# Another table of places for the pieces of a two-layer attention kernel

## The chip, the cores and the metric

The kernel runs on one core of a Trainium2 chip. The metric is the device time of one execution in microseconds (us), as the median of several runs. A core has TensorE (PE, matrix products), VectorE (DVE), ScalarE (ACT) and GpSimd (POOL), each with a queue of its own that it works through in order, and SyncE (SP), which here issues DMAs. An engine that reaches an instruction whose inputs are not ready stands still until a semaphore lets it go on.

## The reference

Two transformer layers run over `x` of 4 batches, 512 rows and 256 columns, with a context of 64 rows and 192 columns for each batch, in float32:

```python
def layer0(x, y, ...):                       # 16 heads of 16
    q = layernorm(x) @ Wq
    k, v = split(layernorm(y) @ Wkv)
    x = x + softmax(q k^T * scale) v @ Wproj + bproj
    return x + gelu(layernorm(x) @ W1 + b1) @ W2 + b2

def layer1(x, context, ...):                 # every weight through fake_quant_w
    x = cross_attn(ln1(x), ln1(x), q1, k1, v1, o1) + x      # self-attention
    x = cross_attn(ln2(x), context, q2, k2, v2, o2) + x
    a, gate = split(ln3(x) @ ff1)
    return (a * gelu(gate)) @ ff2 + x

def fake_quant_w(w):                         # 255 levels between min and max
    delta = (max(w) - min(w)) / 255
    zp = round(-min(w) / delta)
    return (clip(round(w / delta) + zp, 0, 255) - zp) * delta
```

## The kernel before

The work is cut into pieces, each for one engine, one step and one batch: about 770 for TensorE, 550 for VectorE, 520 for ScalarE, and fewer for the rest. `graph()` lists them with what each needs, its planned cost, the PSUM banks that it claims and frees, and the buffers that it takes and gives. The names used below: `xa` is the cross-attention of layer 0, `sa` and `xb` are the self-attention and cross-attention of layer 1; `a1`, `a3`, `b1`, `b2` and `b3` are the layer norms ahead of `xa`, of the feed-forward part of layer 0, of `sa`, of `xb` and of the feed-forward part of layer 1.

A layer norm is a chain over the engines. VectorE takes the statistics of four row blocks (`six` at L2123, `meanvar` at L2126), GpSimd makes `vareps` (L1598) and `rstd` (L1601), VectorE makes the normalised rows `rowz` (L2134), TensorE transposes these (L1724), ScalarE moves the transposes to `full_t` (L1969) and rounds them to `hiT` (L1975), and VectorE makes the remainder `loT` (L2140). Products then run once with `hiT` and once with `loT`. After `rowz`, GpSimd adds a row bias to `x` in place (L1619). Self-attention is two passes over the scores: TensorE computes them (L1759) and VectorE takes the maxima `negmax` (L2167); when a quarter of a batch is done, VectorE makes `neg_cols` of them (L2184, L2186) and TensorE transposes these (L1783); then TensorE computes the scores again with the maximum in the product (L1801), ScalarE takes the exponential `probs` (L2038), and TensorE multiplies by the values (`val`, L1839). In `xa` and `xb` the maxima are L2172, their pieces `neghl` L2200 and L2203, their transposes L1790, and the keys are a masked copy `kcb`, which GpSimd makes (L1626) of VectorE's `kc` (L2111). GpSimd also rounds the weights of layer 1 (L1637, L1641).

The order of the pieces is not written out in the code. The table `PLACE` has a number for every piece: by engine, then by the kind of piece and its batch, a tuple with one number for each piece of that kind. `places()` looks the numbers up, and `order()` goes through the graph with planned costs: again and again it takes, of the pieces whose inputs are there, the one with the lowest number that can have its banks and buffers, and sets it at the earliest planned time. Where a wait of TensorE is planned to be longer than a threshold, it puts filler products of `ident` with `ident` (L1672) into an open bank, as many as fit in a share of the wait:

```python
if eng == PE and start - engine[PE] > WARM_FROM:
    open_ = [(v, i) for i, v in enumerate(bank_at) if v is not None and v <= engine[PE]]
    if open_:
        out.append((start - 1e-6, PE, f"warm:{int((start - engine[PE]) * WARM_SHARE / WARM_TIME)}", len(out)))
```

The result is one list, `ORDER`. Each engine's queue is the part of it that belongs to the engine (`mine(eng)`), and the waits between the queues follow from the graph. A piece has the same planned cost whatever runs beside it on other engines.

Of the kernel before, what the change touches and what calls it, by code (L numbers as in the profile page):

```python
# [365 lines left out]
def order(tasks, place):  # L366
# [49 lines left out]
    while ready:  # L416
# [57 lines left out]
        for a in after[k]:  # L474
# [56 lines left out]
        ("exp:xb", 0): (1300, 1303),
        ("exp:xb", 1): (1345, 1351),
        ("exp:xb", 2): (1796, 1803),
        ("exp:xb", 3): (1868, 1869),
        ("ext", 0): (256, 894),
        ("gate", 0): (1394, 1398, 1414, 1421, 1428, 1432, 1444, 1451),
        ("gate", 1): (1476, 1479, 1503, 1510, 1514, 1540, 1553, 1565),
        ("gate", 2): (1885, 1901, 1914, 1926, 1932, 1937, 1951, 1960),
        ("gate", 3): (1974, 1976, 1985, 1992, 1999, 2011, 2018, 2025),
        ("k:sa", 0): (490, 489),  # L540
        ("k:sa", 1): (644, 774),
        ("k:sa", 2): (934, 972),
# [12 lines left out]
        ("lt:b1", 3): (1469, 1471),
        ("lt:b2", 0): (1162, 1186),
        ("lt:b2", 1): (1249, 1251),
        ("lt:b2", 2): (1709, 1718),
        ("lt:b2", 3): (1825, 1828),
        ("lt:b3", 0): (1376, 1379),  # L560
        ("lt:b3", 1): (1457, 1460),
        ("lt:b3", 2): (1876, 1880),
        ("lt:b3", 3): (1955, 1968),
        ("max:sa", 0): (537, 547, 549, 534, 567, 569, 561, 563, 584, 600, 620, 611, 613, 662, 668, 585, 633, 635,
            659, 670, 677, 650, 598, 648, 723, 717, 737, 698, 676, 695, 710, 731),
        ("max:sa", 1): (754, 772, 761, 781, 797, 747, 803, 793, 856, 864, 869, 834, 806, 862, 848, 850, 891, 873,
            822, 907, 948, 939, 954, 960, 991, 989, 1008, 994, 1002, 1010, 1014, 982),
# [1801 lines left out]
```

## Time and profile before

| | |
|---|---|
| median of 3 runs | 632.35 us (630.35 to 633.64) |
| the profiled execution | 633.86 us, its span 632.1 us |
| mean granted clock of TensorE | 0.986 |
| TensorE busy | 601.2 us (95%) |
| VectorE busy | 496.2 us (79%) |
| ScalarE busy | 394.6 us (62%) |
| GpSimd busy | 169.4 us (27%) |

Busy time is the time in which an engine had an instruction running; TensorE's includes the fillers. The chain of work that ended last is followed back from the last instruction, at each step to what released it, or to the instruction before it on its engine. In the timelines one row stands for a run of like instructions without a break; the time in brackets at its end is what the engine stood idle before it, and what released it. The granted clock is a share of TensorE's full speed.

### The profile page before, as it was taken

How to read it: one execution, taken by the hardware profiler on the slowest of the kernel's cores; microseconds unless marked ns; L12 is line 12 of the kernel's file. 1: busy time of each engine (PE TensorE's matmuls, PEld its weight loads, DVE VectorE, ACT ScalarE, POOL GpSimd, SP SyncE). 2: the span in 40 equal slices, each digit the busy share in tenths (PEclk: the TensorE clock that was granted, in tenths of full speed). 3: DMA queues.
4: the chain of work that ended last, by engine and by line, in shares of the span. 5: the costliest groups of instructions: out<-in, count | busy, mean ns of one | idle time of the engine just before them, and what ended most of it. 6: DMA issues, size and time to landing. Idle time of an engine off the chain costs nothing.

```text
span 632.1 us, 11969 instructions
## 1 busy us (share of the span) xinstructions
PE 601.2 (95%) x4394; PEld 427.1 (68%) x4394; DVE 496.2 (79%) x894; ACT 394.6 (62%) x543; POOL 169.4 (27%) x196
## 2 busy tenths in 40 slices
PE   6999899999999999999999999999999999999996
PEld 6878789788877764254434456788865535778885
DVE  6989985856679799998998876666699974676754
ACT  3764854565656648857776887655635587636542
POOL 4532628422180000027001089304000050211200
PEclk8999999999999999989999999999999889999999
DMA  7313000000381259503650000000462002000010
GB/s 246 134 30 119 8 2 1 13 1 12 122 235 29 75 143 276 149 2 124 179 105 3 4 3 3 1 1 2 150 202 52 5 2 68 2 2 1 1 34 34
DMA packets 21376, 40.68 MB, mean 64 GB/s; under 512 B 2656, under 2 KB 8448, under 8 KB 21056
## 3 DMA queue, kind: packets, MB, share of 16 engines
q1 hardware_dynamic: 21320, 39.91, 21.4%
q8 instruction: 37, 0.61, 0.4%
q14 instruction: 19, 0.16, 0.1%
HBM read 24.93 MB, written 14.97 MB: 63 GB/s over the span
## 4 chain that ended last, share of the span: by engine, by line
PE 66%; DVE 24%; issue 4%; ACT 2%; DMA 2%; POOL 1%; SPq 1%; DVEq 0%; POOLq 0%
PE banks L1654 26%; PE banks L1915 11%; DVE negmax L2167 10%; PE banks L1839 4%; PE banks L1774 3%; PE banks L1759 3%; PE banks L1801 3%; PE banks L1672 3%; DVE rowz L2134 3%; PE banks L1724 3%; PE banks L1865 2%; PE banks L1874 2%; DVE six L2123 2%; PE banks L1854 2%; PE banks L1816 1%
## 5 line engine op out<-in xcount | busy, mean ns | idle before, releaser
L2038 ACT ACTIVATE probs<-banks 128x1024 f32<-128x1024 f32 x160 | 156.2, 1026 | 40.4 <-PE banks L1801 28.1
L2167 DVE TENSOR_REDUCE negmax<-banks 128x2 f32<-128x1024 f32 x128 | 150.9, 1217 | 9.3 <-PE banks L1759 8.8
L1598 POOL TENSOR_SCALAR vareps<-meanvar 128x4 f32<-128x4 f32 x20 | 4.8, 241 | 279.4 <-DVE meanvar L2126 279.0
L1619 POOL TENSOR_TENSOR x<-x,rows 128x256 f32<-128x256 f32 x80 | 62.1, 813 | 52.4 <-DVE rowz L2134 52.4
L1839 PE MATMUL banks<-probs,vx 128*32 128x512 f32 x512 | 68.4, 612 | 0.1
L2248 DVE TENSOR_TENSOR hid_lo<-hid,hid_hi 128x512 fp32r<-128x512 f32 x64 | 45.2, 706 | 29.7 <-ACT hid_hi L2068 29.4
L1759 PE MATMUL banks<-k_stack,q_stack 48*128 48x512 f32 x256 | 54.8, 453 | 4.2 <-DVE negmax L2167 2.1
L1801 PEld LDWEIGHTS banks<-q_stack,k_stack 50*128 50x128 f32 x256 | 23.8, 184 | 51.7 <-issue 47.8
L1801 PE MATMUL banks<-q_stack,k_stack 50*128 50x512 f32 x256 | 54.8, 457 | 2.8 <-DVE negmax L2167 1.5
L2068 ACT CAST hid_hi<-hid 128x512 fp32r<-128x512 f32 x64 | 39.7, 620 | 25.6 <-DVE hid L2241 24.6
L1654 PE MATMUL banks<-hiT,wn_b 128*128 128x512 f32 x128 | 51.2, 400 | 0.6 <-DVE negmax L2167 0.6
L1654 PE MATMUL banks<-loT,wn_b 128*128 128x512 f32 x128 | 50.5, 395 | 0.0
L2172 DVE TENSOR_REDUCE negmax<-banks 128x16 f32<-128x1024 f32 x32 | 37.4, 1216 | 13.7 <-PE banks L1774 13.6
L2060 ACT ACTIVATE hid<-banks,vec 128x512 f32<-128x512 f32 x32 | 22.0, 689 | 40.5 <-PE banks L1654 40.3
L1759 PEld LDWEIGHTS banks<-k_stack,q_stack 48*128 48x128 f32 x256 | 24.0, 184 | 28.9 <-issue 25.8
L1969 ACT ACTIVATE full_t<-banks,vec 128x512 f32<-128x512 f32 x40 | 30.5, 776 | 19.6 <-PE banks L1724 19.5
L1672 PE MATMUL banks<-ident 128*128 128x128 f32 x270 | 40.0, 300 | 1.5 <-POOL ident L1586 1.5
L1672 PEld LDWEIGHTS banks<-ident 128*128 128x128 f32 x270 | 36.8, 212 | 6.2 <-issue 4.3
L2134 DVE TENSOR_SCALAR rowz<-x,meanvar,rstd 128x256 f32<-128x256 f32 x80 | 32.8, 472 | 8.6 <-POOL rstd L1601 6.9
L2063 ACT ACTIVATE hid<-banks,vec,qs 128x512 f32<-128x512 f32 x32 | 24.8, 776 | 23.5 <-PE banks L1654 23.5
L2140 DVE TENSOR_TENSOR loT<-full_t,hiT 128x512 fp32r<-128x512 f32 x40 | 31.6, 807 | 8.8 <-ACT hiT L1975 8.6
L1915 PE MATMUL banks<-w_mlp_hi,hid_hi 128*128 128x256 f32 x128 | 37.4, 292 | 0.0
(186 smaller groups left out, 1415.3 us busy)
## 6 DMA issues: line engine op xcount, KB each, us to landing
q_stack<-q_sa SPq DMA_DIRECT2D x32, 192.0 KB, 4.3
k_stack<-k_sa SPq DMA_DIRECT2D x32, 192.0 KB, 4.0
q_sa<-qx_rows SPq DMA_DIRECT2D x8, 512.0 KB, 2.8
k_sa<-k_parts SPq DMA_DIRECT2D x8, 512.0 KB, 3.3
raw1b<-in_w_dram SPq DMA_DIRECT2D x6, 512.0 KB, 5.3
x<-in_x_dram SPq DMA_DIRECT2D x4, 512.0 KB, 7.3
raw<-in_w_dram SPq DMA_DIRECT2D x2, 1024.0 KB, 9.8
raw1a<-in_w_dram SPq DMA_DIRECT2D x8, 256.0 KB, 3.0
```

The lines of the kernel that those rows point to most:

```text
L1619: nc.gpsimd.tensor_tensor(xs[b][:, t, :], xs[b][:, t, :], rows[:, r, :], ALU.add).then_inc(S(f"biased{b}"), 1)
L1654: last = nc.tensor.matmul(out_, lhs, rhs, start=(i == 0), stop=(i == len(pairs) - 1))
L1672: nc.tensor.matmul(o[:, 0:128], ident[:], ident[:], start=True, stop=True)
L1759: mm = nc.tensor.matmul(o[:, par, :], q_stack[b % 2][r:r + 3 * HD, hp, t * 128:t * 128 + 128], k_stack[b % 2][r:r + 3 * HD, hp, :], start= ...
L1801: mm = nc.tensor.matmul(o[:, par, :], k_stack[b % 2][r:r + 3 * HD + 2, hp, kt * 128:kt * 128 + 128], q_stack[b % 2][r:r + 3 * HD + 2, hp, ...
L1839: mm = nc.tensor.matmul(bank(pv)[VW * j:VW * j + VW, :], vx[b % 2][:, kt, h * VS:h * VS + VW], probs[:, (first + j) % NP, :], start=(kt == ...
L1915: mm = nc.tensor.matmul(o, a_, w_, start=(m == 0 and i == 0 and t % 2 == 0), stop=(m == M - 1 and i == len(ps_) - 1), skip_group_check=True)
L2038: nc.scalar.activation(probs[:, first % NP:first % NP + 2, :], o, ACT.Exp, scale=SCALE).then_inc(release((st, b)), 1)
L2068: nc.scalar.copy(hid_hi[:, m % 2, :], hid[work(LNS[int(name[-1])][-1], b)][:, m % 2, :]).then_inc(S("hid_hi"), 1)
L2134: nc.vector.tensor_scalar(rowz[w][:, t, :], xs[b][:, t, :], meanvar[b][:, t, 0:1], rstd[b][:, t:t + 1], ALU.subtract, ALU.mult).then_inc(S ...
L2167: nc.vector.tensor_reduce(negmax[b][:, t, c:c + 3:2], o, AX.X, ALU.max, negate=True).then_inc(release((st, b)), 1)
L2248: nc.vector.tensor_tensor(hid_lo[w][:, m % 2, :], hid[w][:, m % 2, :], hid_hi[:, m % 2, :], ALU.subtract).then_inc(S("hid_lo"), 1)
```

## The change

Only the numbers in `PLACE` are others. The graph, the planned costs, the buffers and the code that emits instructions are the same. The count of instructions is the same on VectorE (896), ScalarE (545), GpSimd (200) and SyncE (200); on TensorE it goes from 3877 to 3871, because the fillers go from 135 to 129. Some of the 642 changed lines:

```diff
 "pe":
-        ("lt:b2", 0): (1162, 1186),
+        ("lt:b2", 0): (1050, 1073),
-        ("q:xa", 0): (39, 40),
+        ("q:xa", 0): (53, 54),
...
 "dve":
-        ("ck:xa", 0): (43,),
+        ("ck:xa", 0): (40,),
-        ("lz:a1", 2): (47,),
+        ("lz:a1", 2): (35,),
...
 "pool":
-        ("ck:xb", 3): (1705,),
+        ("ck:xb", 3): (1625,),
-        ("lb:a1", 0): (80,),
+        ("lb:a1", 0): (110,),
-        ("lb:a1", 2): (79,),
+        ("lb:a1", 2): (182,),
-        ("ln:b2", 2): (1693,),
+        ("ln:b2", 2): (1682,),
```

Here `lt` are the transposes of `rowz`, `lz` is `rowz`, `ln` the statistics with `vareps` and `rstd`, `lb` the row bias, `ck` the keys (`kc` on VectorE, `kcb` on GpSimd), `q` the query products. Most milestones of a batch move by at most 10 places of some 770 on TensorE; the largest move is that of `lt:b2` of batch 0, 52 places earlier.

In the rows that follow the numbers behind names are those of buffers: `x0_49` to `x3_52` are the four batches of `x`, `meanvar0_98` to `meanvar3_101` and `rstd0_106` to `rstd3_109` go with them; `rowz`, `loT` and `kcb` are shared by batches in turn.

VectorE in the first 25 us, before: `kc`, from which GpSimd makes `kcb`, stands ahead of the `rowz` of batch 2.

```order
L2140 TENSOR_TENSOR loT2_148<-full_t2_149,hiT2_147 128x512 x2
L2111 TENSOR_TENSOR kc_75<-banks,kc_75 128x128
L2134 TENSOR_SCALAR rowz0_53<-x2_51,meanvar2_100,rstd2_108 128x256 x4
L2140 TENSOR_TENSOR loT1_67<-full_t1_68,hiT1_66 128x512 x2
L2090 TENSOR_TENSOR w_att_lo_134<-raw0_127,w_att_hi_133 128x512
```

The same place after the change:

```order
L2140 TENSOR_TENSOR loT2_148<-full_t2_149,hiT2_147 128x512 x2
L2134 TENSOR_SCALAR rowz0_53<-x2_51,meanvar2_100,rstd2_108 128x256 x4
L2111 TENSOR_TENSOR kc_75<-banks,kc_75 128x128
L2140 TENSOR_TENSOR loT1_67<-full_t1_68,hiT1_66 128x512
L2095 BN_STATS ctx_six_110<-ctx_rows1_93 128x6
```

The `rowz` of batch 2 and `kc` have changed places, and the instruction behind `kc` is now a `loT`.

GpSimd from the second context statistics (`ctx_mv`) on, at about 26 us, before:

```order
L1598 TENSOR_SCALAR ctx_mv_111<-ctx_mv_111 128x1
L1601 TENSOR_TENSOR ctx_mv_111<-ctx_mv_111,half_112 128x1
L1619 TENSOR_TENSOR x2_51<-x2_51,rows_89 128x256 x4
L1619 TENSOR_TENSOR x0_49<-x0_49,rows_89 128x256 x4
L1598 TENSOR_SCALAR ctx_mv_111<-ctx_mv_111 128x1
```

The same place after the change:

```order
L1598 TENSOR_SCALAR ctx_mv_111<-ctx_mv_111 128x1
L1601 TENSOR_TENSOR ctx_mv_111<-ctx_mv_111,half_112 128x1
L1598 TENSOR_SCALAR vareps3_105<-meanvar3_101 128x4
L1601 TENSOR_TENSOR rstd3_109<-vareps3_105,half_112 128x4
L1598 TENSOR_SCALAR ctx_mv_111<-ctx_mv_111 128x1
L1601 TENSOR_TENSOR ctx_mv_111<-ctx_mv_111,half_112 128x1
L1626 TENSOR_TENSOR kcb1_74<-kc_75,mask_88 128x2x256 x2
L1619 TENSOR_TENSOR x0_49<-x0_49,rows_89 128x256 x4
```

The eight row-bias additions have left their place; those of batch 0 follow behind the next `kcb`, those of batch 2 later still.

GpSimd around the second layer norm of batch 2 in layer 1 (its `vareps` ran at about 507 us), before:

```order
L1598 TENSOR_SCALAR vareps2_104<-meanvar2_100 128x4
L1601 TENSOR_TENSOR rstd2_108<-vareps2_104,half_112 128x4
L1626 TENSOR_TENSOR kcb1_74<-kc_75,mask_88 128x2x256 x2
L1619 TENSOR_TENSOR x2_51<-x2_51,rows_89 128x256 x4
L1619 TENSOR_TENSOR x3_52<-x3_52,rows_89 128x256 x4
```

After the change:

```order
L1619 TENSOR_TENSOR x1_50<-x1_50,rows_89 128x256 x4
L1626 TENSOR_TENSOR kcb1_74<-kc_75,mask_88 128x2x256 x2
L1598 TENSOR_SCALAR vareps2_104<-meanvar2_100 128x4
L1601 TENSOR_TENSOR rstd2_108<-vareps2_104,half_112 128x4
L1619 TENSOR_TENSOR x2_51<-x2_51,rows_89 128x256 x4
```

`kcb` stands ahead of `vareps` now, and the row bias of batch 3 stands further up.

VectorE at the same place, from one `neg_cols` of batch 3's self-attention to the next, before:

```order
L2186 TENSOR_TENSOR neg_cols_85<-negmax3_116,neg_cols_85 128x8x2
L2167 TENSOR_REDUCE negmax3_116<-banks 128x2
L2234 SCALAR_TENSOR_TENSOR x2_51<-banks,qs_122,x2_51 128x512 x2
L2167 TENSOR_REDUCE negmax3_116<-banks 128x2
L2123 BN_STATS six2_96<-x2_51 128x6 x4
L2126 BN_AGGR meanvar2_100<-six2_96 128x2 x4
L2167 TENSOR_REDUCE negmax3_116<-banks 128x2
L2134 TENSOR_SCALAR rowz0_53<-x2_51,meanvar2_100,rstd2_108 128x256 x4
L2167 TENSOR_REDUCE negmax3_116<-banks 128x2 x3
```

After the change:

```order
L2186 TENSOR_TENSOR neg_cols_85<-negmax3_116,neg_cols_85 128x8x2
L2234 SCALAR_TENSOR_TENSOR x2_51<-banks,qs_122,x2_51 128x512 x2
L2123 BN_STATS six2_96<-x2_51 128x6 x4
L2126 BN_AGGR meanvar2_100<-six2_96 128x2 x4
L2167 TENSOR_REDUCE negmax3_116<-banks 128x2
L2134 TENSOR_SCALAR rowz1_61<-x2_51,meanvar2_100,rstd2_108 128x256 x4
L2167 TENSOR_REDUCE negmax3_116<-banks 128x2 x5
```

Two of the maxima ahead of `rowz` now stand behind it.

## Rows read from the trace of the kernel before

**Rows 1.** Head of the page (busy us, share, instructions), and its chain by engine.

```profile
PE 601.2 (95%) x4394; PEld 427.1 (68%) x4394; DVE 496.2 (79%) x894; ACT 394.6 (62%) x543; POOL 169.4 (27%) x196
...
PE 66%; DVE 24%; issue 4%; ACT 2%; DMA 2%; POOL 1%; SPq 1%; DVEq 0%; POOLq 0%
```

**Rows 2.** Stretches: length; busy PE, PEld, DVE, ACT, POOL; clock, DMA share, GB/s.

```profile
35.00:195.00 160.00, 156.87 (x1288) 131.23 (x1284) 124.06 (x273) 93.76 (x148) 69.01 (x72) 1.00 0.19 56
195.00:365.00 170.00, 162.97 (x1038) 83.47 (x1035) 154.64 (x216) 123.40 (x153) 20.84 (x23) 0.99 0.36 99
...
458.00:500.00 42.00, 39.59 (x241) 25.12 (x242) 41.64 (x54) 20.57 (x26) 0.00 (x0) 0.98 0.36 97
500.00:518.00 18.00, 16.49 (x97) 7.04 (x95) 15.43 (x24) 12.48 (x16) 8.80 (x12) 0.85 0.01 2
```

**Rows 3.** Timeline of VectorE, first 35 us: start, duration, instruction, idle before.

```profile
16.75 1.35 DVE L2134 TENSOR_SCALAR rowz<-x,meanvar,rstd 128x256 f32<-128x256 f32 x4
...
19.99 2.83 DVE L2134 TENSOR_SCALAR rowz<-x,meanvar,rstd 128x256 f32<-128x256 f32 x4
22.74 1.28 DVE L2140 TENSOR_TENSOR loT<-full_t,hiT 128x512 fp32r<-128x512 f32 x2
...
26.73 4.62 DVE L2172 TENSOR_REDUCE negmax<-banks 128x16 f32<-128x1024 f32 x4 [0.42 <-PE banks L1774]
31.38 1.42 DVE L2200 CAST neghl<-negmax 128x32 fp32r<-128x32 f32 x2
...
33.05 0.38 DVE L2103 TENSOR_SCALAR ctx_z<-ctx_rows,ctx_mv 128x192 f32<-128x192 f32 x1
```

**Rows 4.** Timeline of VectorE at 392 us.

```profile
392.58 0.27 DVE L2200 CAST neghl<-negmax 128x32 fp32r<-128x32 f32 x2
```

**Rows 5.** Timeline of GpSimd, 20 to 46 us.

```profile
20.15 2.19 POOL L1626 TENSOR_TENSOR kcb<-kc,mask 128x512 fp32r<-128x512 f32 x2 [1.84 <-DVE kc L2111]
...
27.19 5.58 POOL L1619 TENSOR_TENSOR x<-x,rows 128x256 f32<-128x256 f32 x8
...
44.08 2.04 POOL L1626 TENSOR_TENSOR kcb<-kc,mask 128x512 fp32r<-128x512 f32 x2 [0.69 <-DVE kc L2111]
```

**Rows 6.** Timeline of TensorE, first 35 us.

```profile
30.94 1.28 PE L1672 MATMUL banks<-ident 128*128 128x128 f32 x10
33.19 0.66 PE L1790 MATMUL banks<-ident,neghl 128*128 128x128 f32 x4 [0.97 <-DVE neghl L2203]
```

**Rows 7.** Timeline of TensorE, 500 to 518 us.

```profile
507.61 1.07 PE L1839 MATMUL banks<-probs,vx 128*32 128x512 f32 x8
...
510.76 0.66 PE L1724 MATMUL banks<-ident,rowz 128*128 128x128 f32 x4 [1.42 <-DVE rowz L2134]
...
513.55 2.94 PE L1839 MATMUL banks<-probs,vx 128*32 128x512 f32 x16
```

**Rows 8.** Timeline of VectorE, 500 to 518 us.

```profile
507.89 2.82 DVE L2134 TENSOR_SCALAR rowz<-x,meanvar,rstd 128x256 f32<-128x256 f32 x4 [0.31 <-POOL rstd L1601]
...
515.66 1.88 DVE L2140 TENSOR_TENSOR loT<-full_t,hiT 128x512 fp32r<-128x512 f32 x2
```

**Rows 9.** Timeline of GpSimd, 500 to 518 us.

```profile
506.57 0.19 POOL L1598 TENSOR_SCALAR vareps<-meanvar 128x4 f32<-128x4 f32 x1 [66.47 <-DVE meanvar L2126]
...
507.83 2.08 POOL L1626 TENSOR_TENSOR kcb<-kc,mask 128x512 fp32r<-128x512 f32 x2
510.85 5.54 POOL L1619 TENSOR_TENSOR x<-x,rows 128x256 f32<-128x256 f32 x8 [0.94 <-DVE rowz L2134]
```

**Rows 10.** Timeline of VectorE, 364 to 371 us.

```profile
367.68 1.97 DVE L2134 TENSOR_SCALAR rowz<-x,meanvar,rstd 128x256 f32<-128x256 f32 x4 [1.19 <-POOL rstd L1601]
```

**Rows 11.** Page, groups: instruction, count, busy us, mean ns, idle before.

```profile
L1672 PE MATMUL banks<-ident 128*128 128x128 f32 x270 | 40.0, 300 | 1.5 <-POOL ident L1586 1.5
```

**Rows 12.** Timeline of VectorE, 314 to 332 us.

```profile
314.44 5.96 DVE L2167 TENSOR_REDUCE negmax<-banks 128x2 f32<-128x1024 f32 x5 [0.28 <-PE banks L1759]
...
330.18 1.38 DVE L2134 TENSOR_SCALAR rowz<-x,meanvar,rstd 128x256 f32<-128x256 f32 x4
```

More of the change, by code:

```diff
@@ L666 @@
-        ("val:xb", 3): (1872, 1884),
+        ("ck:xa", 0): (36,),
+        ("ck:xa", 1): (98,),
+        ("ck:xa", 2): (144,),
+        ("ck:xa", 3): (207,),
+        ("ck:xb", 0): (334,),
+        ("ck:xb", 1): (410,),
+        ("ck:xb", 2): (1361,),
+        ("ck:xb", 3): (1458,),
+        ("ctx:xa", 0): (12,),
+        ("ctx:xa", 1): (80,),
+        ("ctx:xa", 2): (129,),
+        ("ctx:xa", 3): (190,),
+        ("ctx:xb", 0): (216,),
+        ("ctx:xb", 1): (370,),
+        ("ctx:xb", 2): (462,),
@@ L819 @@
-        ("val:xb", 2): (1818, 1816),
+        ("ck:xa", 0): (39,),
+        ("ck:xa", 1): (106,),
+        ("ck:xa", 2): (153,),
+        ("ck:xa", 3): (209,),
+        ("ck:xb", 0): (346,),
+        ("ck:xb", 1): (412,),
+        ("ck:xb", 2): (1365,),
+        ("ck:xb", 3): (1461,),
+        ("ctx:xa", 0): (19,),
+        ("ctx:xa", 1): (81,),
+        ("ctx:xa", 2): (136,),
+        ("ctx:xa", 3): (191,),
+        ("ctx:xb", 0): (218,),
+        ("ctx:xb", 1): (385,),
+        ("ctx:xb", 2): (538,),
@@ new lines @@
+        ("v:sa", 1): (840, 741),
+        ("v:sa", 2): (1011, 996),
+        ("v:sa", 3): (1586, 1601),
+        ("val:sa", 0): (745, 794, 833, 869),
+        ("val:sa", 1): (961, 1019, 1068, 1121),
+        ("val:sa", 2): (1171, 1215, 1262, 1309),
+        ("val:sa", 3): (1665, 1723, 1756, 1786),
+        ("val:xa", 0): (117, 121),
+        ("val:xa", 1): (184, 187),
+        ("val:xa", 2): (252, 254),
+        ("val:xa", 3): (407, 409),
+        ("val:xb", 0): (1326, 1329),
+        ("val:xb", 1): (1359, 1360),
@@ new lines @@
+        ("lb:a3", 0): (312,),
+        ("lb:a3", 1): (392,),
+        ("lb:a3", 2): (628,),
+        ("lb:a3", 3): (511,),
+        ("lb:b1", 0): (636,),
+        ("lb:b1", 1): (629,),
+        ("lb:b1", 2): (964,),
+        ("lb:b1", 3): (1471,),
+        ("lb:b2", 0): (1042,),
+        ("lb:b2", 1): (1256,),
+        ("lb:b2", 2): (1703,),
+        ("lb:b2", 3): (1922,),
+        ("lb:b3", 0): (1395,),
+        ("lb:b3", 1): (1487,),
+        ("lb:b3", 2): (1872,),
+        ("lb:b3", 3): (1979,),
@@ new lines @@
+        ("ln:a1", 0): (8,),
+        ("ln:a1", 1): (27,),
+        ("ln:a1", 2): (30,),
+        ("ln:a1", 3): (79,),
+        ("ln:a3", 0): (168,),
+        ("ln:a3", 1): (342,),
+        ("ln:a3", 2): (397,),
+        ("ln:a3", 3): (451,),
+        ("ln:b1", 0): (396,),
+        ("ln:b1", 1): (513,),
+        ("ln:b1", 2): (881,),
+        ("ln:b1", 3): (1152,),
+        ("ln:b2", 0): (1039,),
+        ("ln:b2", 1): (1229,),
+        ("ln:b2", 2): (1682,),
+        ("ln:b2", 3): (1812,),
+        ("ln:b3", 0): (1370,),
@@ L1116 @@
-        ("store", 2): (2003,),
+        ("ctx0", 0): (2,),
+        ("ctxl:xa", 2): (84,),
+        ("ctxl:xa", 3): (82,),
+        ("ctxl:xb", 0): (215,),
+        ("ctxl:xb", 1): (274,),
+        ("ctxl:xb", 2): (305,),
+        ("ctxl:xb", 3): (371,),
+        ("free:sa", 0): (577,),
+        ("free:sa", 1): (884,),
+        ("free:sa", 2): (1045,),
+        ("free:sa", 3): (1730,),
+        ("kl:sa", 0): (497, 536),
+        ("kl:sa", 1): (661, 819),
+        ("kl:sa", 2): (943, 1086),
+        ("kl:sa", 3): (1500, 1579),
@@ L1117 @@
+        ("qr:sa", 3): (1502, 1542, 1567, 1622),
+        ("raw", 0): (119, 226, 228, 229, 230, 231, 233, 235, 703, 713, 769, 801, 802, 816),
+        ("rows", 0): (399, 1394),
+        ("rows_in", 0): (107,),
+        ("store", 0): (1565,),
+        ("store", 1): (1630,),
+        ("store", 2): (1995,),
         ("store", 3): (2035,),
         ("w0:kv", 0): (0,),
[L1119 to L1122 removed]
+        ("w0:proj", 0): (3,),
```

852 lines of the change are left out of this document (379 added, 473 removed), and 274 rows, old and new, of the table PLACE.

## The prediction

> **What bounds the kernel now.** First the head of the page and its chain of work that ended last [rows 1]: TensorE is busy 95% of the span and makes up 66% of the chain, VectorE 24%, waiting on nothing visible 4%. So time is won only where TensorE stands idle, runs filler products (L1672) or runs at the lower clock. The table by stretches [rows 2] says where that is. From 35 to 195 us TensorE is 98% busy (156.87 of 160) and no order can give much there; what is gained before 35 should reach 195 whole. From 195 to 365 VectorE is busy 154.64 of 170 (91%), from 458 to 500 41.64 of 42 (99%): there the row maxima of the self-attention set the pace. From 500 to 518 TensorE is busy 16.49 of 18 at a granted clock of 0.85, the lowest of these stretches.
>
> Inside a stretch I looked for instructions that took longer than their like while GpSimd worked. At the start, four rowz of VectorE took 2.83 beside GpSimd's kcb, where the four before took 1.35; two neghl took 1.42 beside eight row-bias additions, where two like them took 0.27 at 392.58 [rows 3 to 5]. At 507.89 four rowz took 2.82 beside kcb again, at 515.66 two loT took 1.88 beside row-bias additions against 1.28 at 22.74 [rows 3, 8, 9], at 367.68 four rowz took 1.97 beside a rounding step [rows 10]. These overlaps sit in front of TensorE's waits: 0.97 for neghl [rows 6] and 1.42 for rowz [rows 7].
>
> **What the change is.** The instructions are the same but for fillers: 135 filler instructions of TensorE become 129. All else is order, so every term is a difference of place.
>
> *Start.* VectorE now does the rowz of batch 2 ahead of kc, so GpSimd's kcb, which waits for kc, no longer starts beside that rowz: 2.83 − 1.35 = 1.48 less. The eight row-bias additions leave their place at 27.19 for later, so neghl takes 0.27 again: 1.42 − 0.27 = 1.15 less. Against this: ctx_z (0.38 [rows 3]) now stands among the four maxima, and loT of batch 1 is next to kcb now; by the loT rows that costs 1.88 − 1.28 = 0.60. VectorE thus reaches the end of neghl about 1.48 + 1.15 − 0.38 − 0.60 = 1.65 earlier. TensorE has to follow: half of a query product (L1654) moves from before the maxima's products to behind them, still in front of the transposes of neghl at 33.19. What gives is the wait of 0.97 there and the ten fillers of 1.28 in front of it, of which two instructions (0.3 each by the group's mean [rows 11], run half hidden) stay: 0.97 + 1.28 − 0.6 = 1.65 at most. I take **−1.5**. Bounds: −2.2 if kcb and loT don't disturb each other, 0 if loT waits for all of kcb (2.19) and TensorE loses at its own changed order what it saves. Behind the changed GpSimd pieces the vareps and rstd of batch 3 now wait for VectorE's meanvar at about 34 (the neghl pieces at 31, then rowz's statistics, by estimate); queued behind them are ctx_mv and the kcb of batch 1, which before began at 44.08 [rows 5], so some 6 us are to spare.
>
> *500 to 518.* Before, GpSimd stood idle for 66.47 until vareps of batch 2 came at 506.57, did that, rstd, kcb, then the row biases of batches 2 and 3 in the one run of 5.54 [rows 9]. Now kcb stands ahead of vareps and batch 3's row bias is done long before. On VectorE two maxima fewer stand ahead of rowz: 2 × 1.19 (five took 5.96 [rows 12]) = 2.4; rowz loses the overlap, 2.82 − 1.35 = 1.5. One of the two, though, filled VectorE's wait for the products that the additions to x need, so that 1.2 of the 2.4 turn into idle time. With these, rowz ends about 2.7 earlier, and TensorE, which waited 1.42 for it, waits no more. The stretch also ran partly at the lower of the two clock levels: 16 val products took 2.94 at 513.55 right behind that wait, where 8 took 1.07 at 507.61 [rows 7], 0.80 lost. If TensorE doesn't stand still, I expect the clock to hold: 1.42 + 0.80 = 2.2, and the same fall touches the transposes beside it, 0.2 more by estimate. The two maxima are paid behind rowz, but TensorE was not waiting for neg_cols at 516: it came to them late, after that val. I take **−2.4**. Bounds: −4.1 (1.42 and all that a clock of 0.85 costs in 18 us, 0.15 × 18 = 2.7 [rows 2]), −0.7 (VectorE's idle eats the rest, or the clock falls for another wait).
>
> A rule bears on both places. What the rows show is the 1.4 to 1.5 added to four rowz, while four maxima beside the row-bias additions took 4.62, or 1.155 each, no more than the 1.19 elsewhere [rows 3, 5, 12]. The Trainium skill ("SBUF — State Buffer", section "Who interferes with whom") says that VectorE and GpSimd share one pair of ports under an exclusive lock, that a tensor_scalar or a tensor_tensor with two SBUF inputs can be shut out by the GpSimd instruction that came first, and that tensor_reduce never is. By it the row-bias run moved beside the maxima at 508 to 511 is free, as in the rows; but it speaks against the start, where kcb now holds the lock when loT comes: −1.5 would shrink to about −0.5, and the sum with it to −3.1.
>
> *Around 368.* The rounding steps move ahead, so the four rowz need not meet one: 1.97 − 1.35 = 0.6. TensorE waits directly on this rowz. **−0.6**, between that and 0 (another rounding step can take the place).
>
> *392 to 416.* Here 16 filler instructions become 12, while two context products move behind the cross-attention's val, and batch 3's row bias now runs beside the loT in front of the feed-forward layer, +0.6 by the loT rows for each pair. **+0.4**, between −1 and +1. *436 to 447.* The row bias of batch 3 runs right after another rowz; one overlap ends and one begins: 0, −1 to +1.
>
> *Fillers.* Six instructions of two records, 12 × 40.0 / 270 = 1.8 of TensorE's time [rows 11]. They only fill waits, so I count 0 beside the waits above; −1.8 is the bound.
>
> *195 to 365.* Maxima, exps and val of batches 0 to 2 are shuffled, and the transposes of rowz of batch 0 (second layer norm) come 52 places earlier in TensorE's queue. VectorE's work there is the same in sum. I take 0, −3 to +3.
>
> Sum: −1.5 − 2.4 − 0.6 + 0.4 = −4.1. The profiled execution took 633.86 (its span of 632.1 and 1.76 around it), so its like would take 629.8. It lies 1.5 above the median 632.35; the changed kernel's median is then 632.35 − 4.1 = **628.3**.
>
> **Rivals.**
> *A wash.* The overlaps don't vanish but change partners: kcb against loT at the start (0 instead of −1.5), batch 3's row bias against two loT groups, and at 508 VectorE's idle eats all but 0.7. Then −0.7 − 0.6 + 0.4 = −0.9: **631.5**. The lock rule above points this way at the start, and so does the row of loT beside row biases [rows 8]. For it, too: the number of GpSimd pieces and their 169.4 us are unchanged, and most moves are of a few places. That the new table hardly changes anything falls in here too. Against it: at 508 the new partner of the row bias is a maximum, and maxima took no longer beside one [rows 3, 5].
>
> *Much more.* VectorE's 15.4 us of idle in 195 to 365 come down because the maxima have their banks in time; 4 of them, with the forecast's other terms 632.35 − 8.1: **624.3**. For it: the order there is the one most changed. Against it: at 91% busy little has been left lying.
>
> *Slower.* The early transposes of rowz. TensorE works its queue in order. VectorE finished its third neg_cols before 314.44 [rows 12]; in the new order four maxima (4 × 1.19 = 4.8) and the four rowz (1.35) follow before TensorE may transpose: 314.4 + 4.8 + 1.35 = 320.5, while TensorE has two val groups and seven pairs of score products ahead of them, 30 products at 1.07 / 8 [rows 7] or 4.0 and some changes of shape, so that it is there at about 319: +1.5 standing still. Two loT (1.3) come forward into a VectorE without slack: +1.3. If this decides, the gain at 508 is also lost, since VectorE is late there as before, and a clock fall follows the wait (0.8): with the start at 0, 1.5 + 1.3 + 0.8 − 0.3 (half of 368's) = +3.3, **635.7**. It decides if rowz arrives on VectorE later than TensorE at the transposes. Before, the rowz ran only at 330.18 [rows 12] and its transposes stood 52 places further back; that slack is gone. Against it: a wait of TensorE there lets it catch up later, since VectorE sets the pace of the stretch.
>
> **How the numbers follow.** About 0.5% (3.2 us) can be told from no change, so faster is below 629.2 and slower above 635.5. The forecast has 0.44, much more 0.07, the wash 0.35, the slower case 0.14. Of the forecast's share a little falls above 629.2, and of the wash's and the slower case's a little on either side: faster 0.50, same 0.38, slower 0.12. The range goes from 622.5 (all lower bounds at the places and a third of the shuffle's: −2.2 − 4.1 − 0.6 − 1 − 1 − 1 = −9.9) to 635.5, leaving out most of the slower case and the tail of much more, under 0.2 together.
>
> **What would show it.** Right: in the changed trace the four rowz in front of kc take 1.35, neghl takes 0.27, TensorE's wait in front of the neghl transposes falls from 0.97 and exp begins 1.5 earlier; near 505 the four rowz take 1.4 with no kcb beside them, TensorE's wait of 1.42 is gone and the clock of that stretch is above 0.85. Wrong: loT at about 21 takes over 2; a new wait of over 1 us on rowz near 319; a fall of the clock at a new place; or the maxima of batches 0 to 2 end later than before, in which case all that is won at the start is gone at 365.

## The result, and the profile after

The changed kernel takes **626.01 us** against 632.0 for the kernel before; the ratio is 0.9894 with a 95% interval of 0.9869 to 0.9919, so 6.0 us (5.1 to 8.3) or 1.1% faster (forecast: 628.3, range 622.5 to 635.5). The first profiled execution of it ran TensorE some three times slower from start to end (1892.31 us) and tells nothing of the order; the lines here are from a second series of the same kernel: 626.09 against 631.95, ratio 0.9904 (0.9879 to 0.9929), the profiled execution with a span of 627.2. Its mean granted clock is 0.986, as in the profile of before with its span of 632.1.

Head of the page and chain by engine, after (as [rows 1]):

```profile
PE 595.4 (95%) x4382; PEld 421.3 (67%) x4382; DVE 492.1 (78%) x894; ACT 394.3 (63%) x543; POOL 170.0 (27%) x196
...
PE 71%; DVE 16%; DMA 3%; issue 3%; POOL 3%; ACT 2%; SPq 1%; DVEq 0%; POOLq 0%; ACTq 0%
```

Stretches after (as [rows 2]; length, busy time of the five engines, clock, DMA share, GB/s):

```profile
195.00:365.00 170.00, 162.63 (x1037) 81.58 (x1035) 154.22 (x228) 122.57 (x150) 28.91 (x31) 0.97 0.34 98
...
500.00:518.00 18.00, 17.48 (x116) 6.84 (x112) 11.86 (x21) 16.47 (x22) 4.01 (x6) 1.00 0.02 5
```

VectorE's share of the chain falls from 24% to 16%, and in 500 to 518 the clock is 1.00 instead of 0.85. Group of the rowz, before and then after (instruction, count, busy us, mean ns, idle before):

```profile
L2134 DVE TENSOR_SCALAR rowz<-x,meanvar,rstd 128x256 f32<-128x256 f32 x80 | 32.8, 472 | 8.6 <-POOL rstd L1601 6.9
L2134 DVE TENSOR_SCALAR rowz<-x,meanvar,rstd 128x256 f32<-128x256 f32 x80 | 27.8, 412 | 10.6 <-POOL rstd L1601 9.7 <-PE banks L1915 0.8
```

The same 80 instructions take 5.0 us less: 12 of them took over 0.55 us each before and one does now, where the mean is 0.41. The other two kinds did not gain over the whole kernel: of the 40 loT, 11 take over 0.72 us in both profiles (31.6 and 31.1 us by group), and the two instructions of neghl, 16 of each, take 6.1 us before and 6.4 after, since the neghl of batch 3 at 119 us now runs beside GpSimd. What the single places show after. Timeline of VectorE and of GpSimd at the start (as [rows 3, 5]):

```profile
18.76 1.38 DVE L2134 TENSOR_SCALAR rowz<-x,meanvar,rstd 128x256 f32<-128x256 f32 x4
...
20.55 1.46 DVE L2140 TENSOR_TENSOR loT<-full_t,hiT 128x512 fp32r<-128x512 f32 x1 [0.21 <-ACT hiT L1975]
...
22.41 1.04 DVE L2140 TENSOR_TENSOR loT<-full_t,hiT 128x512 fp32r<-128x512 f32 x1
...
30.11 0.27 DVE L2200 CAST neghl<-negmax 128x32 fp32r<-128x32 f32 x2
```

```profile
20.42 2.49 POOL L1626 TENSOR_TENSOR kcb<-kc,mask 128x512 fp32r<-128x512 f32 x2 [2.56 <-DVE kc L2111]
```

Timeline of TensorE at the start, first one row of before, then after (as [rows 6]; the last row is the first exp, that is the score products that ScalarE takes the exponential of; it began at 34.72 before):

```profile
25.74 1.63 PE L1774 MATMUL banks<-kcb,qx_rows 64*128 64x256 f32 x24
```

```profile
24.11 1.63 PE L1774 MATMUL banks<-kcb,qx_rows 64*128 64x256 f32 x24 [0.76 <-DVE qx_rows L2158]
...
30.15 0.60 PE L1672 MATMUL banks<-ident 128*128 128x128 f32 x4
30.75 0.66 PE L1790 MATMUL banks<-ident,neghl 128*128 128x128 f32 x4
...
32.22 0.97 PE L1816 MATMUL banks<-qx_rows,kcb 32*128 32x512 f32 x12
```

Timeline at the second layer norm of batch 2, VectorE and then TensorE (as [rows 7, 8]):

```profile
501.86 1.38 DVE L2134 TENSOR_SCALAR rowz<-x,meanvar,rstd 128x256 f32<-128x256 f32 x4
503.92 5.93 DVE L2167 TENSOR_REDUCE negmax<-banks 128x2 f32<-128x1024 f32 x5 [0.68 <-PE banks L1759]
...
510.19 1.29 DVE L2140 TENSOR_TENSOR loT<-full_t,hiT 128x512 fp32r<-128x512 f32 x2
```

```profile
503.81 0.66 PE L1724 MATMUL banks<-ident,rowz 128*128 128x128 f32 x4
...
507.09 1.06 PE L1839 MATMUL banks<-probs,vx 128*32 128x512 f32 x8
```

And GpSimd there (as [rows 9]):

```profile
503.39 2.80 POOL L1619 TENSOR_TENSOR x<-x,rows 128x256 f32<-128x256 f32 x4 [1.56 <-DVE rowz L2134]
```

At the start rowz takes 1.38, neghl 0.27, TensorE no longer waits for neghl, and exp begins 2.5 earlier. The price is there too: kcb's new partner is loT, two loT take 1.46 + 1.04 = 2.50 instead of 1.28, and TensorE now waits 0.76 for qx_rows, which VectorE makes behind them, ahead of the maxima's products. At 500 to 518 rowz takes 1.38, TensorE's wait of 1.42 is gone, the row bias runs beside five maxima that take 1.19 each as ever, and loT is back to 1.29.

Two things in this profile were not in the forecast. At 236 to 237 us TensorE waits for transfers, 0.86 and 0.64, where before has one such wait of 0.39, and behind them the granted clock falls for the stretch of 237 to 248:

```profile
235.99 0.50 PE L1759 MATMUL banks<-k_stack,q_stack 48*128 48x512 f32 x2 [0.86 <-DMA q_stack<-q_sa]
237.13 0.80 PE L1801 MATMUL banks<-q_stack,k_stack 50*128 50x512 f32 x2 [0.64 <-DMA q_stack<-n_sa]
```

```profile
237.00:248.00 11.00, 10.87 (x46) 3.91 (x46) 8.33 (x10) 6.35 (x8) 0.00 (x0) 0.53 0.69 214
```

And behind 520 us the transposes of batch 2's rowz (third layer norm of layer 1) now stand ahead of the val of batch 3's cross-attention (L1854) in TensorE's queue, and TensorE waits for that rowz. Before, at the same place, it waited less, for probs, and the rowz was there in time (TensorE, before, then after):

```profile
567.36 1.09 PE L1854 MATMUL banks<-probs,vc 64*32 64x512 f32 x16 [1.20 <-ACT probs L2038]
```

```profile
561.63 1.97 PE L1724 MATMUL banks<-ident,rowz 128*128 128x128 f32 x8 [2.24 <-DVE rowz L2134]
```

### The profile page after: what moved, and what is told of

It is laid out like the page before. It is cut to its first block, busy times and chain, and to the rows that moved or that the text cites. A ratio compares the mean times of both kernels' runs of the same rounds, so it can differ in the third digit from the quotient of the medians.

```text
span 1890.5 us, 11945 instructions
## 1 busy us (share of the span) xinstructions
PE 1883.5 (100%) x4382; PEld 1107.1 (59%) x4382; DVE 498.8 (26%) x894; ACT 406.1 (21%) x543; POOL 161.4 (9%) x196
## 4 chain that ended last, share of the span: by engine, by line
PE 100%; DVE 0%; DVEq 0%; issue 0%; POOL 0%; POOLq 0%
PE banks L1654 35%; PE banks L1915 14%; PE banks L1839 11%; PE banks L1759 6%; PE banks L1801 6%; PE banks L1672 6%; PE banks L1774 4%; PE banks L1865 4%; PE banks L1724 3%; PE banks L1854 3%; PE banks L1816 2%; PE banks L1874 2%; PE banks L1783 1%; PE banks L1820 1%; PE banks L1790 1%; PE banks L1682 0%
## 5 line engine op out<-in xcount | busy, mean ns | idle before, releaser
L1839 PE MATMUL banks<-probs,vx 128*32 128x512 f32 x512 | 217.3, 1818 | 0.0
L1654 PE MATMUL banks<-loT,wn_b 128*128 128x512 f32 x128 | 140.2, 1095 | 0.0
L1654 PE MATMUL banks<-hiT,wn_b 128*128 128x512 f32 x128 | 140.1, 1095 | 0.0
L1759 PE MATMUL banks<-k_stack,q_stack 48*128 48x512 f32 x256 | 120.8, 979 | 0.0
L1672 PEld LDWEIGHTS banks<-ident 128*128 128x128 f32 x258 | 107.5, 537 | 17.3 <-issue 13.9
L1672 PE MATMUL banks<-ident 128*128 128x128 f32 x258 | 113.7, 651 | 1.5 <-POOL ident L1586 1.5
L1915 PE MATMUL banks<-wn_b,hid_hi 128*128 128x256 f32 x128 | 87.7, 685 | 0.0
L1915 PE MATMUL banks<-wn_b,hid_lo 128*128 128x256 f32 x128 | 86.0, 672 | 0.0
L1915 PE MATMUL banks<-w_mlp_hi,hid_lo 128*128 128x256 f32 x128 | 84.5, 660 | 0.0
L1915 PE MATMUL banks<-w_mlp_lo,hid_hi 128*128 128x256 f32 x128 | 84.5, 660 | 0.0
```

The source lines that it names most:

```text
L1654: last = nc.tensor.matmul(out_, lhs, rhs, start=(i == 0), stop=(i == len(pairs) - 1))
L1672: nc.tensor.matmul(o[:, 0:128], ident[:], ident[:], start=True, stop=True)
L1759: mm = nc.tensor.matmul(o[:, par, :], q_stack[b % 2][r:r + 3 * HD, hp, t * 128:t * 128 + 128], k_stack[b % 2][r:r + 3 * HD, hp, :], start= ...
L1839: mm = nc.tensor.matmul(bank(pv)[VW * j:VW * j + VW, :], vx[b % 2][:, kt, h * VS:h * VS + VW], probs[:, (first + j) % NP, :], start=(kt == ...
L1915: mm = nc.tensor.matmul(o, a_, w_, start=(m == 0 and i == 0 and t % 2 == 0), stop=(m == M - 1 and i == len(ps_) - 1), skip_group_check=True)
```

## The experiments

The places can be mixed by their numbers: of the 2036 pieces those whose number in before lies in a range stand in the order of after, all others in that of before. A lead is how much earlier the same piece of TensorE starts than in the profile of before, by one profile of each kernel. A cut is the place where one order ends and the other begins. Where the order differs, `order()` sets other fillers and deals out other banks, so that a kernel of the table can have more or fewer fillers than the 135 of before.

| kernel | median us, before beside it | ratio (95% interval) |
|---|---|---|
| start, 0 to 45 us | 629.99, 631.95 | 0.9970 (0.9954 to 0.9987) |
| 45 to 195 us | 632.22, 632.99 | 0.9990 (0.9970 to 1.0011) |
| 195 to 372 us | 636.71, 631.95 | 1.0064 (1.0042 to 1.0085) |
| 372 to 458 us | 637.0, 632.99 | 1.0056 (1.0040 to 1.0072) |
| 458 to 520 us | 630.48, 631.95 | 0.9976 (0.9955 to 0.9997) |
| 45 to 458 us together | 630.99, 632.34 | 0.9972 (0.9950 to 0.9994) |
| after, with 195 to 372 of before | 631.6, 632.99 | 0.9985 (0.9958 to 1.0012) |
| before, kcb ahead of vareps at 507 | 630.4, 632.99 | 0.9955 (0.9933 to 0.9976) |
| before, rowz ahead of kc at 20 | 631.7, 632.34 | 1.0003 (0.9976 to 1.0031) |
| before, row biases later at 27 | 635.55, 632.34 | 1.0054 (1.0032 to 1.0077) |
| after, with 458 to 520 of before and kcb first | 632.45, 632.34 | 1.0008 (0.9989 to 1.0027) |

**The changed kernel again.** 

> The changed kernel once more, with a profile. By the prediction's terms: the four rowz in front of kc near 20 us take 1.35 and the two neghl 0.27, exp of batch 0 begins 1.5 us earlier than 34.72; at 500 to 518 rowz takes about 1.4, TensorE's wait of 1.42 on rowz is gone and the granted clock of the stretch is above 0.85; sum about -4. By the rival 'much more' the stretch from 195 to 365 is shorter by about 4 on top. By the wash, loT near 21 us takes over 2 and the stretch at 508 keeps a wait of about 1. By the slower rival TensorE waits over 1 us on rowz near 319.

The start and the place at 508 are read above: both overlaps of rowz with kcb are gone. The slower rival's wait is not there; it was a matter of a tenth. VectorE, then TensorE, at the early transposes of batch 0:

```profile
312.84 4.61 DVE L2167 TENSOR_REDUCE negmax<-banks 128x2 f32<-128x1024 f32 x4
317.37 1.37 DVE L2134 TENSOR_SCALAR rowz<-x,meanvar,rstd 128x256 f32<-128x256 f32 x4
```

```profile
318.80 0.66 PE L1724 MATMUL banks<-ident,rowz 128*128 128x128 f32 x4
```

rowz ends at 318.74 and TensorE takes it at 318.80 without a wait.

**The start alone.**

```diff
 "dve":
-        ("lz:a1", 2): (47,),
+        ("lz:a1", 2): (35,),
 "pool":
-        ("lb:a1", 0): (80,),
+        ("lb:a1", 0): (109,),
...
```

> Before, but the pieces of the first 45 us (the 126 lowest numbers) in the order of after. Theory (overlaps of VectorE and GpSimd at the start): -1.5 us, carried to the end since TensorE is full up to 195. Rival (the lock passes from rowz to loT, or the gain is absorbed where VectorE sets the pace): 0 at the end, with exp of batch 0 begun less than 0.5 earlier or the lead gone at 365.

Measured −0.30%, 1.9 us (0.8 to 2.9). The lead at the first exp is 3.24, at 195 us 3.20, and still 2.8 at 380 us (each of the two profiles has one fall of the clock between 195 and 380): TensorE, full from 35 to 195, carries it, and the stretch from 195 to 365, whose pace VectorE sets, doesn't eat it. Here loT came out better than in the changed kernel (VectorE, then GpSimd):

```profile
20.29 0.69 DVE L2140 TENSOR_TENSOR loT<-full_t,hiT 128x512 fp32r<-128x512 f32 x1
...
21.50 0.93 DVE L2140 TENSOR_TENSOR loT<-full_t,hiT 128x512 fp32r<-128x512 f32 x1
```

```profile
20.46 2.87 POOL L1626 TENSOR_TENSOR kcb<-kc,mask 128x512 fp32r<-128x512 f32 x2 [2.55 <-DVE kc L2111]
```

loT began 0.17 ahead of kcb and took 0.69, and kcb took 2.87 where it had taken 2.19; in the changed kernel kcb began 0.13 ahead, and loT took 1.46. Who began first decided who was slowed. That is what the Trainium skill says ("SBUF — State Buffer", section "Who interferes with whom": issue order decides who blocks); these rows agree with it. Which way it goes differs between profiles: of the four profiles with the new start, loT began ahead in three, by 0.17 us each time, and took 0.68 or 0.69; in the changed kernel's it came second, and there TensorE began the maxima's products at 24.11 instead of 23.43 to 23.65.

**Only rowz ahead of kc.**

```diff
 "dve":
-        ("ck:xa", 0): (43,),
+        ("ck:xa", 0): (45,),
-        ("lz:a1", 2): (47,),
+        ("lz:a1", 2): (43,),
 "pool":
-        ("ln:a1", 2): (45,),
+        ("ln:a1", 2): (42,),
```

(With the ranks between moved up by one or two; only these two pieces change places in any queue, and all banks and fillers are those of before.)

> Before, with only the rowz of batch 2 and kc changed in place on VectorE at 20 us (TensorE's, ScalarE's and GpSimd's queues as before). Theory: rowz 1.35 instead of 2.83, the loT behind kc loses part of it again (0.3 to 0.6 by the start-only run, where two loT took 0.69 and 0.93 beside kcb), so neghl begins about 0.9 earlier and exp of batch 0 too. Rival (the lock: loT is shut out for all of kcb): loT takes over 3, neghl begins no earlier.

Ratio 1.0003: nothing. VectorE, then TensorE:

```profile
18.84 1.37 DVE L2134 TENSOR_SCALAR rowz<-x,meanvar,rstd 128x256 f32<-128x256 f32 x4
...
20.86 2.67 DVE L2140 TENSOR_TENSOR loT<-full_t,hiT 128x512 fp32r<-128x512 f32 x2 [0.45 <-ACT hiT L1975]
```

```profile
23.67 0.47 PE L1654 MATMUL banks<-hiT,w_att_hi 128*128 128x512 f32 x1 [1.16 <-DVE loT L2140]
```

rowz loses 2.83 − 1.37 = 1.46 and the two loT gain 2.67 − 1.28 = 1.39: the overlap is handed on whole, and TensorE waits 1.16 for loT (0.24 before). The rival was right for this edit by itself, though its loT of over 3 was too long.

**Only the row biases later.**

```diff
 "pool":
-        ("lb:a1", 0): (80,),
-        ("lb:a1", 2): (79,),
+        ("lb:a1", 0): (120,),
+        ("lb:a1", 2): (183,),
...
```

(Those of batch 0 come behind the kcb of batch 1, those of batch 2 behind the fourth context statistics.)

> Before, with only the row bias of batches 2 and 0 at 27 us moved back on GpSimd, behind the kcb of batch 1 and the third context statistics (VectorE's queue as before; two groups of fillers differ, near 50 and 60 us). Theory: neghl 0.27 instead of 1.42, exp of batch 0 begins 1.15 earlier. The end gains no more than that, and loses it again where the row bias is late. Rival (TensorE's own queue holds it): neghl is short but exp begins at most 0.5 earlier.

Slower by 0.54%, but not here. TensorE at the start:

```profile
26.26 1.64 PE L1774 MATMUL banks<-kcb,qx_rows 64*128 64x256 f32 x24
...
32.58 0.64 PE L1790 MATMUL banks<-ident,neghl 128*128 128x128 f32 x4
```

From the maxima's products to the transposes of neghl it takes 6.32 where before took 33.19 − 25.74 = 7.45: 1.13 less, the forecast's 1.15. The lead is lost between 64 and 80 us, where it goes from 0.6 to −5.2: TensorE runs 36 filler instructions where before has 10 in 1.38, and then still waits for VectorE:

```profile
72.25 4.29 PE L1672 MATMUL banks<-ident 128*128 128x128 f32 x36
78.43 1.08 PE L1816 MATMUL banks<-qx_hi,kcb 32*128 32x512 f32 x12 [1.90 <-DVE rowz L2214]
```

In before the same products began at 73.25 without a wait. The edit is not as small as its two numbers: the fillers go from 135 to 153, and from 64 us on many pieces get another bank. So this run shows what the row bias does to neghl, and its time says nothing of the row bias itself.

**kcb ahead of vareps, one number.**

```diff
 "pool":
-        ("ck:xb", 3): (1705,),
+        ("ck:xb", 3): (1693,),
-        ("ln:b2", 2): (1693,),
+        ("ln:b2", 2): (1694,),
...
```

(The numbers between move up by one; only these two pieces change places in any queue.)

> Before, with one number changed: GpSimd's kcb of batch 3 stands ahead of vareps of batch 2 (about 507 us). TensorE's, VectorE's and ScalarE's queues are those of before. Theory (the overlap of kcb and rowz is what TensorE's wait of 1.42 comes from): rowz takes 1.4 instead of 2.82, the wait shrinks to about 0, and the time by 1.4 at most. Rival (VectorE is held by the maxima): rowz ends earlier but the maxima behind it meet the same banks, and the end moves by under 0.5.

Measured −0.45%, 2.8 us (1.5 to 4.2), with the queues of all other engines, the banks and the fillers as before. VectorE; TensorE; the stretch:

```profile
504.60 1.38 DVE L2134 TENSOR_SCALAR rowz<-x,meanvar,rstd 128x256 f32<-128x256 f32 x4 [0.31 <-POOL rstd L1601]
```

```profile
506.03 0.66 PE L1724 MATMUL banks<-ident,rowz 128*128 128x128 f32 x4
```

```profile
500.00:518.00 18.00, 17.15 (x118) 7.43 (x121) 13.63 (x25) 16.71 (x22) 6.79 (x10) 1.00 0.16 53
```

rowz is back to 1.38, the wait of 1.42 is gone, the clock 1.00. That is the forecast's mechanism in its barest form. By the trace it is worth less than the time says: the lead grows by 1.9 from 508 to 531 us, 1.4 of it at the wait. That the time lies above the 1.4 at most of the expectation is in part the clock, 0.991 in the mean of these executions and 0.987 in those of before beside them (see the sum, below).

**458 to 520 us.** GpSimd's kcb stands ahead of vareps here too, by other numbers, and some 50 lines more change, of maxima, exps and row biases.

> Before, but the pieces from about 458 to 520 us (numbers 1526 to 1742) in the order of after; GpSimd's kcb stands ahead of vareps of batch 2 here too. Theory: -2.4 us (1.42 of wait and about 1 of clock), rowz about 1.4. Rival (VectorE's idle eats it): -0.7 to 0, with TensorE waiting elsewhere in the stretch.

Measured −0.24%, 1.5 us; its interval and that of the single number overlap. From 458 to 531 us the lead grows by 2.6 here and by 3.5 with the one number (1.6 of the 3.5 is a fall of the clock at 498 us that only the profile of before has). Moving the two maxima and the row bias of batch 3 added nothing that can be seen.

**195 to 372, and 372 to 458 us.**

> Before, but the pieces from about 195 to 372 us (numbers 591 to 1279: self-attention of batches 0 to 2) in the order of after. Forecast: 0 us. 'Much more': -3 to -4, VectorE's idle time of 15.4 in that stretch shrinks. The slower rival: +1.5 to +3, with a new wait on rowz at the early transposes of batch 0.

> Before, but the pieces from about 372 to 458 us (numbers 1280 to 1525) in the order of after. Forecast: +0.4 (between -1 and +1): 16 filler instructions become 12, but batch 3's row bias stands beside the loT ahead of the feed-forward layer. If instead the lead of after over before is made here, -1.5 or more. By the milestones of the changed kernel (lead 2.3 at 380 us, 1.5 to 1.9 at 471 to 479) it loses 0.4 here.

Both 0.6% slower. Neither is the order's own doing; the cut is, as the run from 45 to 458 us in one piece shows further down. In the first, MLP pieces of before's stretch ahead meet maxima of after's, TensorE is planned to wait, and `order()` sets 22 fillers between 196 and 217 us, where no other kernel has any; the longest run of them:

```profile
214.95 2.05 PE L1672 MATMUL banks<-ident 128*128 128x128 f32 x16
```

In the second, GpSimd's rounding steps, which after's order does in the stretch ahead, all fall due at the cut, in front of a vareps (at 408.18) that VectorE and TensorE wait for (GpSimd; VectorE; TensorE):

```profile
406.10 2.00 POOL L1641 TENSOR_SCALAR wn_b<-raw1b,qs 128x512 fp32r<-128x512 f32 x1
```

```profile
409.53 1.38 DVE L2134 TENSOR_SCALAR rowz<-x,meanvar,rstd 128x256 f32<-128x256 f32 x4 [4.21 <-POOL rstd L1601]
```

```profile
410.96 1.09 PE L1724 MATMUL banks<-ident,rowz 128*128 128x128 f32 x8 [0.88 <-DVE rowz L2134]
```

In before this rowz waited 1.20, in the changed kernel 1.43.

**After, with the middle of before.**

> After, but the pieces from about 195 to 372 us in the order of before. If the new order of the middle costs time (before with the new middle was 4 slower), this is faster than the changed kernel by 2 to 4: 622 to 624 us. Rival: the new middle fits only the new part ahead of it, and the 4 us came from the seam; then this is as slow as the changed kernel or slower, 626 to 630.

As slow as before. Its lead is 5.0 at 380 us and 0.4 at 412: the same bunch of rounding steps (rowz waits 4.22), so the cut decides again and this says nothing of the middle.

**45 to 195 us.**

> Before, but the pieces from about 45 to 195 us (numbers 126 to 590) in the order of after. Forecast: 0, since TensorE is 98% busy there. The milestones of the changed kernel speak against it: its lead grows from 2.5 at 35 us to 4.8 at 202 us, which would be -1.5 to -2 here. Rival: that gain is bound to the changed start, and alone it is 0.

Nothing that can be measured, as forecast; the lead of up to 4.8 that the changed kernel's profile shows at 202 us came from an exp that stands further up in the queue.

**45 to 458 us in one piece.** No cut between the roundings and their users.

> Before, but all pieces from about 45 to 458 us (numbers 126 to 1525) in the order of after, with no seam between the roundings of GpSimd and the pieces that wait for them. If the two slower runs (the middle alone, the part behind it alone) were slow by their seams, this is faster than before by 1.5 to 3, which is what the changed kernel's gain leaves over beside the start (-1.6 at like clock) and 508. Rival: the new middle is slower by itself, and this is 2 or more slower than before.

Measured −0.28%, 1.8 us (0.4 to 3.2): the two kernels that were slower were so by their cuts. The lead is about 0 at the end of batch 0's exps (270 us), 3.0 at the end of batch 2's (380) and 1.8 at 472. Of the 3.0 up to 1.3 may be the fall of the clock at 280 us that the profile of before has and this one has not. The waits for transfers at 236 us are here too, 0.38 and 1.01, but no fall of the clock behind them.

**After, with 458 to 520 of before and kcb first.**

> After, but the pieces from about 458 to 520 us in the order of before with the one change of kcb ahead of vareps. That one change alone was worth 1.8 at like clock, the whole new order of this place only 0.7; if both add to the rest, this is faster than the changed kernel by about 1: 625. Rival: the place gives the same by either order, and this is within 0.5 of the changed kernel.

Wrong: as slow as before, 1% slower than the changed kernel. At the cut kcb came to stand earlier and met another rowz, that of batch 3 (VectorE, then GpSimd):

```profile
434.71 2.52 DVE L2134 TENSOR_SCALAR rowz<-x,meanvar,rstd 128x256 f32<-128x256 f32 x4 [0.22 <-PE banks L1915]
```

```profile
433.89 2.54 POOL L1626 TENSOR_TENSOR kcb<-kc,mask 128x512 fp32r<-128x512 f32 x2
```

So kcb, out of the way at 505, is in the way here, and 0.65 of the lead goes between 412 and 441. Another 1.4 goes between 441 and 472 (1.1 in the changed kernel too) and 1.8 between 516 and 531 (0.9 with the one number, 1.2 in the start alone); what is over in these was not found. The last 2.2 go between 545 and 575, in the wait for rowz of 2.24 and a fall of the clock behind it, as in the changed kernel.

## Why the prediction was right, and where it was not

*What bounds the kernel.* Right. The gain came from places where TensorE waited, and the lead made before 35 us passed the full stretch to 195 unchanged (3.24 and 3.20, the start alone).

*Start, −1.5.* Right in sign and mechanism, if anything too small: 1.9 (0.8 to 2.9) by time, 2.5 to 3.2 by the lead at the first exp. Up to 1.0 of that lead is the draw: profiles with the start of before have 0.1 to 1.0 there too. The terms of rowz (1.45) and neghl (1.15) were met to a tenth. Two gains were missing: VectorE's idle 0.48 ahead of kc and 0.42 ahead of the maxima, both closed by the new order (0.21 opened ahead of loT), and TensorE's bound of "1.65 at most" was wrong, since it counted only the wait and the fillers just ahead of neghl; the maxima's products themselves could start earlier (24.11 instead of 25.74) once half of the query products stood behind them. The term of loT against kcb, +0.60, was between the two outcomes, 0.34 and 1.22; the larger is the sign of being wrong "loT takes over 2" (2.50 for two), and yet the first exp began 2.50 earlier in that profile. And the terms don't stand alone: rowz ahead of kc by itself is worth nothing, because everything goes to loT; in the whole start other pieces stand between the two loT, and TensorE doesn't need loT's products ahead of the maxima.

*500 to 518, −2.4.* Right in sign and in the wait, too high in the fall of the clock. By time it is 2.8 (1.5 to 4.2) for the one number and 1.5 (0.2 to 2.8) for the whole place. The wait and the fall behind it are gone; but the fall is a chance, not a certainty. Before's order of this place, with its wait of 1.42 to 1.44, was profiled eight times, and the clock fell within 2 us of the wait in five of them; in the five profiles without the wait it fell in none. TensorE in the start alone (no fall), then in 45 to 458 us (fall):

```profile
506.39 0.66 PE L1724 MATMUL banks<-ident,rowz 128*128 128x128 f32 x4 [1.44 <-DVE rowz L2134]
...
508.63 1.92 PE L1839 MATMUL banks<-probs,vx 128*32 128x512 f32 x16
...
511.44 0.60 PE L1783 MATMUL banks<-ident,neg_cols 128*8 128x128 f32 x4 [0.46 <-DVE neg_cols L2186]
...
513.28 0.47 PE L1654 MATMUL banks<-hiT,wn_a 128*128 128x512 f32 x1 [0.58 <-issue]
```

```profile
507.43 0.65 PE L1724 MATMUL banks<-ident,rowz 128*128 128x128 f32 x4 [1.44 <-DVE rowz L2134]
...
510.30 2.85 PE L1839 MATMUL banks<-probs,vx 128*32 128x512 f32 x16
```

The same val products take 1.92 or 2.85: 0.93 for a fall, near the 0.80 of the sum. But not all of it is won when the fall stays away. In the three profiles with the wait and without the fall the lead over before grows by 1.56 up to the scores behind val, and 0.47 of it is left at 518: TensorE, early now, stands still for neg_cols (0.46 in the start alone) and once more ahead of the next query products (0.58, what ended it is not in the trace). The prediction said that TensorE came late to neg_cols; it did, but only behind a fall. So the sum's 0.80 + 0.2 is twice what a fall costs here, and with 1.4 for the wait and 0.5 in five of eight executions the place is worth some 1.7, by estimate. The step "two maxima fewer ahead of rowz" was not needed: with them left in place the wait is gone as well.

*368, −0.6.* The row is as forecast: the four rowz at 365.45 take 1.38, and TensorE, which waited 0.62 for them before, does not wait. What that is worth in time was not tried apart.

```profile
365.45 1.38 DVE L2134 TENSOR_SCALAR rowz<-x,meanvar,rstd 128x256 f32<-128x256 f32 x4 [1.20 <-POOL rstd L1601]
```

*392 to 447, +0.4.* The new overlap is there: the two loT at 408.56 take 1.82 beside the row bias (0.68 and 0.69 before). The lead is 1.9 at 382 and 1.9 at 412, 1.5 at 472: within the bounds.

*195 to 365, 0.* Mis-sized, within its bounds of −3 to +3. All from 45 to 458 is worth 1.8 (0.4 to 3.2) by time where the terms for it summed to −0.2: most of what the forecast's 4.1 lacks to 6.0, though 0.7 of it may be the clock (see the sum). It is made in the self-attention of batches 1 and 2, behind 270 us. In the changed kernel's own profile the stretch doesn't show it, for the fall at 237 us: the lead is 2.1 at 195 and 2.3 at 380. Which of the moved pieces does it stays open: no single one was tried, and cuts inside the stretch cost more than it is worth.

*The wash* was right of one edit alone (rowz and kc), not of the whole. *The slower case* was right that the slack at the early transposes would go, but rowz was there 0.06 us before it was needed: the forecast's 320.5 for it was 1.8 late, as VectorE came to the four maxima at 312.84 and not at 314.4. That it came out so close is luck.

*The signs of being wrong.* Besides the two loT, a fall of the clock at a new place came, at 237 us, and with it batch 0's maxima ended 2.6 later than before; those of batch 2 ended 0.3 earlier. In two other profiles with the same order there TensorE waited for the same transfers (1.39 and 0.82 in sum) and the clock held, so this fall too is a chance. A new wait on rowz came as well, not near 319 but at 561: the forecast has no term for what lies behind 520 us. Between 545 and 575 the lead falls by 2.0 and 2.2 in the two profiles with this order and a fall of the clock behind the wait, and by 0.7 in the one without.

*The sum.* The start, 45 to 458 and 458 to 520 alone give −0.30, −0.28 and −0.24%, together −0.82, against −1.06 (−1.31 to −0.81) for the whole; the rest is within the errors. But some of these go with the clock. Executions of before have a mean span of 631.6 at a clock of 0.986 (35 of them) and of 628.7 at 0.995 (9), or 0.32 us for each 0.001. The mean clock of 45 to 458 was 0.9918, beside before's 0.9895, that of 458 to 520 was 0.9928, beside 0.9903, and that of the one number 0.9909, beside 0.9875. By that 0.7, 0.8 and 1.1 us of their gains go with the clock, of which one fall less at 512 is a part. The start has none of it (0.9901 beside 0.9903). How much of the rest the order brings, and how much is the draw of executions, stays open. What is shown with its cause is the start (1.9) and kcb against rowz (some 1.7); about 2.4 of the 6.0 are not traced to any piece.

## What to carry to other kernels

Look in a trace for instructions that take longer than their like while a neighbouring engine works, ask whether TensorE waits on them, and move the neighbour, not the slow one, to beside something that doesn't mind (here: maxima). Check what takes the place next to it: an overlap that is only handed on gains nothing. And when parts of an order are tried singly, a cut through a chain of producers and consumers can cost more than the part is worth, so test with the cut in a place where no queue is ahead of its users.

## What was not expected of the hardware

A program's span follows its granted clock from run to run. Beside the changed kernel, before ran at a clock of 0.986 with spans of 630.9 to 633.0 (seven executions) and at 0.995 with 628.6 to 628.8 (four); the changed kernel ran at 0.986 with 627.2 and at 0.994 with 623.0 to 624.0 (one and three). At like clock the gain of the changed kernel is thus about 4.5 to 5.3, and 3 us between two executions of one kernel can be the clock alone. The fall at 498 us in the profile of before, ahead of the place, was in only one other profile with the same order there, so a lead read from one profile should be read with the clock beside it.
